# Result rows finished in the rounds of the last layer, and two normalisations taken by halves, in a four-layer graph network

### What does this kernel compute?

```python
def _layernorm(x, axis=-1, eps=1e-05):
    m = jnp.mean(x, axis=axis, keepdims=True)
    v = jnp.var(x, axis=axis, keepdims=True)
    return (x - m) / jnp.sqrt(v + eps)
...
# layer 0: msg = einsum('ei,eio->eo', x[src], weight[etype]);  layer 1: x[src] * e;  layer 2: x[src]
# each: out = segment_sum(msg, dst)
...
# layer 3, per edge (ALPHA = 0.25, C110 = 1/sqrt(3), MUL = 8)
h = jax.nn.relu(edge_feat @ W1 + b1)
w = (h @ W2 + b2).reshape(e, 4, MUL, MUL)
m0 = ALPHA * (jnp.einsum('ei,eio->eo', s_e * sh0[:, None], w_000) + C110 * jnp.einsum('eim,em,eio->eo', v_e, sh1, w_110))
m1 = ALPHA * (jnp.einsum('ei,em,eio->eom', s_e, sh1, w_011) + jnp.einsum('eim,eio->eom', v_e * sh0[:, None, None], w_101))
out0 = segment_sum(m0, dst) + SI_SCALE * (s @ si_w0)
out1 = segment_sum(m1, dst) + SI_SCALE * jnp.einsum('nim,io->nom', v, si_w1)
...
x = _layernorm(x + _L0_gnn_ref(x, L0_gnn_weight, src, dst, edge_type_64), axis=-1)
x = _layernorm(x + _L1_gnn_ref(x, edge_index, edge_weight), axis=-1)
x = _layernorm(x + _L2_gnn_ref(x, edge_index), axis=-1)
x = _layernorm(x + _L3_gnn_ref(x, edge_index, edge_attr_4, edge_attr_32, ...), axis=-1)
```

### What was edited?

In the last layer, from round 17 to round 30, VectorE ends each round by normalising four blocks (`done_sums`, `done_scale`), with ScalarE taking the root (`done_root`) after its four chunks of that round. The 56 blocks finished so are stored behind ScalarE's last chunk, and the eight left are normalised and stored after the last chunk. The normalisations of the second and third layer go by two halves of 32 blocks, each operation over one half; the split of x for the third layer goes by halves too, and TensorE's first count set waits for the first half alone, its third for the second.

```diff
+DONE = 17
+DONE_BLOCKS = 4
...
+    DONE_STEPS, DONE_STD, DONE_READY = AHEAD_STEPS + 4 * len(PARTS), AHEAD_STD + 2 * len(PARTS) + 4, 1 + ROUNDS - AHEAD
+    DONE_TURNS = ROUNDS - 1 - DONE
...
+        cen_done, sq_done_part = [table_out[:, k, 0:SUPER * F].rearrange("p (b f) -> p b f", f=F) for k in range(2)]
...
+            def normalise_halves(l, store):
+                first, last = slice(0, HALF_BLOCKS), slice(HALF_BLOCKS, BLOCKS)
+                act.wait_ge(sq_done, 2 * l + 1)
+                act.activation(sq[:, first, :], cen[:, first, :], ACT.Square).then_inc(sq_done, 1)
+                act.wait_ge(part_sq, LAST_SQ + 2 * l - 1)
+                act.activation(sq[:, last, :], cen[:, last, :], ACT.Square).then_inc(part_sq, 1)
+                act.wait_ge(std_done, 2 * l + 1)
+                act.activation(st2[:, first], st1[:, first], ACT.Sqrt, bias=epsc[:, :], scale=1.0 / F
+                               ).then_inc(std_done, 1)
+                act.wait_ge(part_std, LAST_STD + 2 * l - 1)
+                act.activation(st2[:, last], st1[:, last], ACT.Sqrt, bias=epsc[:, :], scale=1.0 / F
+                               ).then_inc(part_std, 1)
+                if store:
+                    act.wait_ge(x_ready, l + 1)
+                    act.dma_start(node_rows(rows[l + 1]), xn[:, :, :]).then_inc(rows_out[l], 16)
...
-                    normalise(1, store=False)
+                    normalise_halves(1, False)
                     wide_sums(1, COUNT_SETS)
-                    normalise(2)
+                    normalise_halves(2, True)
...
+            def done_root(r, length):
+                act.wait_ge(part_std, r * 2 + (DONE_STD + 1))
+                act.activation(st2[:, 0:length], st1[:, 0:length], ACT.Sqrt, bias=epsc[:, :], scale=1.0 / F
+                               ).then_inc(part_std, 1)
+            def store_done(turns, first, end):
+                act.wait_ge(ahead_ready, DONE_READY + turns)
+                act.dma_start(node_rows(out)[:, first:end, :], xn[:, first:end, :]).then_inc(rows_out[3], 16)
+            def last_layer(wide):
+                hidden_units(0, 0)
+                scale_rows(0, 0, 0)
+                with looped(act, 0, ROUNDS - 1 if wide else DONE) as it:
+                    for s in range(SLOTS):
+                        beside(it * SLOTS + s, s, it)
+                if not wide:
+                    with looped(act, 0, DONE_TURNS) as r:
+                        for s in range(SLOTS):
+                            beside(r * SLOTS + (DONE * SLOTS + s), s, r + DONE)
+                        done_root(r, DONE_BLOCKS)
+                for s in range(SLOTS):
+                    beside(CHUNKS - SLOTS + s, s, ROUNDS - 1, following=s + 1 < SLOTS)
+                if wide:
+                    normalise(3)
+                    act.wait_ge(rows_out[3], 16)
+                else:
+                    most = DONE_TURNS * DONE_BLOCKS
+                    store_done(DONE_TURNS, 0, most)
+                    done_root(DONE_TURNS, BLOCKS - most)
+                    store_done(DONE_TURNS + 1, most, BLOCKS)
+                    act.wait_ge(rows_out[3], 32)
             act.wait_ge(w3_ready, 1)
-            hidden_units(0, 0)
-            scale_rows(0, 0, 0)
-            with looped(act, 0, ROUNDS - 1) as it:
-                for s in range(SLOTS):
-                    beside(it * SLOTS + s, s, it)
-            for s in range(SLOTS):
-                beside(CHUNKS - SLOTS + s, s, ROUNDS - 1, following=s + 1 < SLOTS)
-            normalise(3)
-            act.wait_ge(rows_out[3], 16)
+            regular = is_regular(act)
+            with act.If(regular):
+                last_layer(False)
+            with act.Else():
+                last_layer(True)
...
+                if i in (0, 2):
+                    pe.wait_ge(parts_ready, i // 2 + 1)
...
-                    pe.wait_ge(parts_ready, 1)
...
+            def normalise_halves(l):
+                wide = (SUPER if l == 1 else 4) // 2
+                halves = [slice(0, HALF_BLOCKS), slice(HALF_BLOCKS, BLOCKS)]
+                for h, at in enumerate(halves):
+                    mean = st1[:, at].unsqueeze(2).to_broadcast([P, HALF_BLOCKS, F])
+                    by_quarter = xn[:, at, :].rearrange("p (m g a) f -> p m g (a f)", m=wide, g=4)
+                    link(dve.tensor_tensor(by_quarter, by_quarter, psum[:, 0:4, HALF_BLOCKS * 8 * h:HALF_BLOCKS * 8 * (h + 1)].rearrange(
+                        "p g (m n) -> p m g n", m=wide), ALU.add))
+                    link(dve.tensor_reduce(st1[:, at], xn[:, at, :], AX.X, ALU.add))
+                    link(dve.tensor_scalar(st1[:, at], st1[:, at], 1.0 / F, None, ALU.mult))
+                    dve.tensor_tensor(cen[:, at, :], xn[:, at, :], mean, ALU.subtract
+                                      ).then_inc((sq_done, part_sq)[h], 1)
+                for h, at in enumerate(halves):
+                    if h == 0:
+                        dve.wait_ge(sq_done, 2 * l + 2)
+                    else:
+                        dve.wait_ge(part_sq, LAST_SQ + 2 * l)
+                    dve.tensor_reduce(st1[:, at], sq[:, at, :], AX.X, ALU.add).then_inc((std_done, part_std)[h], 1)
+                for h, at in enumerate(halves):
+                    scale = st3[:, at].unsqueeze(2).to_broadcast([P, HALF_BLOCKS, F])
+                    if h == 0:
+                        dve.wait_ge(std_done, 2 * l + 2)
+                    else:
+                        dve.wait_ge(part_std, LAST_STD + 2 * l)
+                    link(dve.reciprocal(st3[:, at], st2[:, at]))
+                    scaled = dve.tensor_tensor(xn[:, at, :], cen[:, at, :], scale, ALU.mult)
+                    if h == 0:
+                        link(scaled)
+                    else:
+                        scaled.then_inc(x_ready, 1)
...
-                    normalise(1, by_gathers=False)
+                    normalise_halves(1)
                     dve.wait_ge(x_ready, 2)
-                    link(dve.tensor_copy(x_parts[:, :, 0, :], xn[:, :, :]))
-                    link(dve.tensor_tensor(rest, xn[:, :, :], x_parts[:, :, 0, :], ALU.subtract))
-                    link(dve.tensor_copy(x_parts[:, :, 1, :], rest))
-                    link(dve.tensor_tensor(rest, rest, x_parts[:, :, 1, :], ALU.subtract))
-                    dve.tensor_copy(x_parts[:, :, 2, :], rest).then_inc(parts_ready, 1)
+                    for at in (slice(0, HALF_BLOCKS), slice(HALF_BLOCKS, BLOCKS)):
+                        rest_h = rest[:, at, :]
+                        link(dve.tensor_copy(x_parts[:, at, 0, :], xn[:, at, :]))
+                        link(dve.tensor_tensor(rest_h, xn[:, at, :], x_parts[:, at, 0, :], ALU.subtract))
+                        link(dve.tensor_copy(x_parts[:, at, 1, :], rest_h))
+                        link(dve.tensor_tensor(rest_h, rest_h, x_parts[:, at, 1, :], ALU.subtract))
+                        dve.tensor_copy(x_parts[:, at, 2, :], rest_h).then_inc(parts_ready, 1)
                     dve.wait_ge(strip_turned[1], 1)
                     dve.sem_inc(slot_freed, 2 * CHUNKS)
-                    normalise(2, by_gathers=False)
+                    normalise_halves(2)
...
+            def done_sums(r, first, length, added_due):
+                blocks = bass.ds(first, length)
+                cen_r, sq_r = cen_done[:, 0:length, :], sq_done_part[:, 0:length, :]
+                steps = lambda n: r * 6 + (DONE_STEPS + n)
+                dve.wait_ge(added[3], added_due)
+                dve.wait_ge(ahead_ready, r + DONE_READY)
+                dve.scalar_tensor_tensor(cen_r, acc[:, blocks, :], ALPHA, xn[:, blocks, :], ALU.mult, ALU.add
+                                         ).then_inc(part_steps, 1)
+                dve.wait_ge(part_steps, steps(1))
+                dve.tensor_reduce(st1[:, 0:length], cen_r, AX.X, ALU.add).then_inc(part_steps, 1)
+                dve.wait_ge(part_steps, steps(2))
+                dve.tensor_scalar(st1[:, 0:length], st1[:, 0:length], 1.0 / F, None, ALU.mult).then_inc(part_steps, 1)
+                dve.wait_ge(part_steps, steps(3))
+                dve.tensor_tensor(cen_r, cen_r, st1[:, 0:length].unsqueeze(2).to_broadcast([P, length, F]), ALU.subtract
+                                  ).then_inc(part_steps, 1)
+                dve.wait_ge(part_steps, steps(4))
+                dve.tensor_tensor(sq_r, cen_r, cen_r, ALU.mult).then_inc(part_steps, 1)
+                dve.wait_ge(part_steps, steps(5))
+                dve.tensor_reduce(st1[:, 0:length], sq_r, AX.X, ALU.add).then_inc(part_std, 1)
+            def done_scale(r, first, length):
+                dve.wait_ge(part_std, r * 2 + (DONE_STD + 2))
+                dve.reciprocal(st3[:, 0:length], st2[:, 0:length]).then_inc(part_steps, 1)
+                dve.wait_ge(part_steps, r * 6 + (DONE_STEPS + 6))
+                dve.tensor_tensor(xn[:, bass.ds(first, length), :], cen_done[:, 0:length, :],
```

(37 more changed lines are left out.)

### Where does the old version spend its time?

One profiled execution on the slowest core, in us unless ns is written; L12 is line 12 of the kernel. 1 busy time (PEld: TensorE's weight loads), 2 busy tenths in 40 slices (PEclk: granted clock), 3 DMA queues, 4 the chain that ended last, 5 costly groups with the idle time before them and its releaser, 6 DMA issues.

```text
span 5780.4 us, 132909 instructions
## 1 busy us (share of the span) xinstructions
PE 4918.3 (85%) x47121; PEld 3934.1 (68%) x47122; DVE 4332.3 (75%) x8247; ACT 2951.7 (51%) x7177; POOL 4007.1 (69%) x4168
## 2 busy tenths in 40 slices
PE   8788888888888886766777999999999999999997
PEld 4478787877787775443433777777777777777776
DVE  4488888888888884111111899999999999999998
ACT  5555555555555552000001666666666666666664
POOL 0777777777777777777501777777777777777774
PEclk7566665666666666777787787888888888888887
DMA  9754455666566568999996111111111111111111
GB/s 333 290 189 176 176 187 197 209 216 228 206 211 233 205 223 291 364 364 364 340 311 177 27 30 28 28 28 28 30 28 28 28 29 29 28 28 28 28 30 20
DMA packets 596624, 865.48 MB, mean 150 GB/s; under 512 B 170817, under 2 KB 418690, under 8 KB 579458
## 3 DMA queue, kind: packets, MB, share of 16 engines
q1 hardware_dynamic: 363858, 385.79, 21.3%
q10 hardware_dynamic: 99504, 406.06, 18.0%
q0 software_dynamic: 133120, 71.57, 7.3%
HBM read 455.19 MB, written 406.85 MB: 149 GB/s over the span
## 4 chain that ended last, share of the span: by engine, by line
POOL 61%; issue 21%; DMA 9%; PE 5%; DVE 2%; ACT 1%; POOLq 0%; another core or an unknown queue 0%; ACTq 0%; SPq 0%; DVEq 0%
POOL gathered L612 61%; DMA arena<-adj 5%; PE psum L1067 2%; DMA rel_table<-arena 1%; DMA table_out<-adj 1%; PE psum L1039 1%; DMA arena<-counts 1%; PE psum L875 1%; PE psum L933 0%; ACT table_out L664 0%; ACT arena L664 0%; PE psum L902 0%; PE psum L1054 0%; DMA gathered<-rel_table,idx 0%
## 5 line engine op out<-in xcount | busy, mean ns | idle before, releaser
L612 POOL DMA_INDIRECT gathered<-x_rows,idx x2048 | 1944.0, 949 | 909.7 <-issue 624.7
L612 POOL DMA_INDIRECT gathered<-rel_table,idx x2048 | 1997.1, 975 | 637.5 <-issue 634.6
L1157 PE MATMUL psum<-w,arena 65*128 65x256 f32 x4096 | 1202.8, 446 | 1.9 <-DVE arena L1772 1.9
L1157 PEld LDWEIGHTS psum<-w,arena 65*128 65x128 f32 x4096 | 893.1, 226 | 274.7 <-issue 142.7
L720 ACT COPY arena<-psum 128x512 f32<-128x512 f32 x1024 | 602.9, 589 | 855.1 <-PE psum L983 796.9
L933 PE MATMUL psum<-arena 128*128 128x184 f32 x4096 | 891.8, 378 | 7.7 <-DVE acc L1487 7.7
L933 PEld LDWEIGHTS psum<-arena 128*128 128x128 f32 x4096 | 857.5, 236 | 44.5 <-issue 8.3
L933 PE MATMUL psum<-gathered,arena 128*128 128x32 f32 x4096 | 702.5, 343 | 201.9 <-DMA gathered<-rel_table,idx 201.7
L933 PEld LDWEIGHTS psum<-gathered,arena 128*128 128x128 f32 x4096 | 691.6, 267 | 229.8 <-issue 156.0
L834 ACT ACTIVATE arena<-gathered,sh 128x32 f32<-128x32 f32 x2048 | 448.1, 307 | 517.2 <-DMA gathered<-x_rows,idx 517.2
L1772 DVE TENSOR_TENSOR arena<-psum,arena 128x256 f32<-128x256 f32 x1536 | 670.5, 490 | 0.0
(11 more groups left out here) (213 smaller groups left out, 5292.4 us busy)
## 6 DMA issues: line engine op xcount, KB each, us to landing
adj<-arena ACTq DMA_DIRECT2D x128, 2048.0 KB
arena<-adj SPq DMA_DIRECT2D x93, 2048.0 KB, 21.8
counts<-arena ACTq DMA_DIRECT2D x128, 512.0 KB
arena<-counts SPq DMA_DIRECT2D x64, 1024.0 KB, 11.7
arena<-adj SPq DMA_DIRECT2D x40, 1024.0 KB
rel_table<-table_out ACTq DMA_DIRECT2D x32, 1024.0 KB, 9.7
rel_table<-arena ACTq DMA_DIRECT2D x32, 1024.0 KB, 9.9
gathered<-rel_table,idx POOLq DMA_INDIRECT x2048
```

Source lines behind the costliest of these rows:

```text
L612: pool.indirect_dma_start(gathered[:, s, j, :], None, rows[l], bass.IndirectOffsetOnAxis(ap=idx[:, s, j:j + 1], axis=0),).then_inc(rows_in ...
L1157: mm = pe.matmul(pair[g % 2][:, WN * q:WN * q + WN], hidden[:, s % 2, q, P * g:P * g + P], w2[:, :], start=True, stop=True)
```

### How long did it take before?

| what | before |
|---|---|
| median of the runs (lowest to highest) | 5786.74 us (5782.89 to 5788.76) |
| the profiled execution's own time, its span | 5782.22 us, 5780.4 us |
| busy over the span: PE, DVE, ACT, POOL | 85%, 75%, 51%, 69% |
| busy in the last layer's stretch 4660 to 5720 us (1060 us): PE, PEld, DVE, ACT, POOL | 990.1, 776.5, 987.4, 697.6, 798.6 us |
| granted clock of TensorE in that stretch | 0.81 |
| third layer's split of x: three casts and two subtractions over 128x2048 | 3 x 1.23 us and 2 x 2.29 us |
| VectorE operation over 128x128, 128x256, 128x512, 128x2048 elements, float32 | 0.29, 0.42, 0.68, 2.29 us |
| second and third layer's normalisation, VectorE idle for ScalarE's square and root | 3.9 us and 0.8 us, both layers together |

### What happened to the run time?

The kernel now needs 1.1% more time.

| what | before | changed |
|---|---|---|
| median (lowest to highest), runs on the same chip | 5786.81 us (5782.63 to 5790.14), 10 runs | 5843.1 us (5834.94 to 5872.92), 8 runs |
| ratio to before, 95% interval | | 1.0109 [1.0093, 1.0124] |
| span of the profiled execution | 5780.4 us | 5843.2 us |
| mean of 13 rounds, from VectorE's last add of round 17 to that of round 30 | 80.4 us | 85.5 us |
| last add of the last layer, to the end of the span | 5756.76, 23.6 us | 5833.94, 9.3 us |

The rows of the last add are 5756.76 and 5833.94 us, its span's end less that is the tail. The round's mean is (5670.85 - 4625.90)/13 before and (5739.02 - 4627.53)/13 after, by the starts of the second row of each such add.

What follows compares the result with a forecast made beforehand. The prediction took GpSimd to set the last layer's pace, the other engines following closely. Root stalls of +56 us less 21 us of savings gave +35 us, so 5822 us, range 5770 to 5855.

Steps and rivals of the forecast that it cites:

- Who sets the pace: Last layer: GpSimd sets the pace, 25 chunks in 500 us, waiting for nothing but its own issue.
- 2 to 2.5 us of slack: Last layer: what TensorE (0.5 us a chunk) and VectorE (0.6 us) have spare in a round of 80 us.
- The stall: Last layer's round end: ScalarE's root delays its copy from 4563.3 to about 4569.2 us, some 6 us, with TensorE waiting.
- the 2 us a round that the prediction let the round win back: Last layer: of the 6 us delay in each round, about 2 us are won back.
- 14 x 4 = 56: Last layer's 14 rounds with the root: each loses about 4 us, about 56 us together.
- 15 us at the end: After the last chunk: only eight blocks, about 4 us, and a shorter store remain; about 15 us saved.
- 2 us by the halves: Normalisation by halves: hides some of the 3.9 and 0.8 us ScalarE waits, lengthens passes; about 2 us net saved.
- 4 us by the earlier first count set: First count set: starts after half of the 8.3 us of splitting, 4 us saved.
- +56 - 21 = +35 us: Whole kernel: 56 us lost in 14 last-layer rounds against 21 us saved; 35 us slower.
- The strongest case against the forecast: Last layer: TensorE and VectorE win each stall back, the 21 us stand alone, 5766 us; faster by over 0.2%: 0.22.

### Why was the prediction right, and the term that it left out?

**What happened.** The kernel became 56 us slower, 5843.1 against 5786.8 us, because ScalarE waits for VectorE at the root and so holds TensorE. ScalarE's order puts the root of the four blocks between the round's last one-hot and the next copy of turned edges. VectorE begins the sums only after its own last add of the round, and ScalarE is at the root well before: in one trace stretch of 500 us it stood idle there six times, 57.3 us in all. TensorE needs the copy for its hidden units, and has the second group of edge weights queued behind them. Cause and size are shown by runs: with the sums taken one chunk earlier, and all the work kept, the kernel took 5770.1 us, 73 us less than the changed kernel; with the root of the rounds left out and VectorE's work kept in place it took 5771.2 us; and a bare wait of ScalarE for VectorE's last add, put into the kernel before, made that 5834.0 us instead of 5788.7.

**Who sets the pace.** The prediction read from GpSimd's waits that the gathers set 80 us a round and that the other engines have 2 to 2.5 us of slack. The pace held, and the slack was larger than read: with the root of the rounds left out, 3.2 us stood between VectorE's last add and its next chunk's first product in the round looked at (0.1 to 0.7 us before), and the rounds stayed at 80.3 us against 80.4. With the sums one chunk earlier they took 80.3 us too, and VectorE's wait for edge weights fell from 14.6 to 2.1 us in 500 us. GpSimd's pace is seen in its starts and not in its share of busy time: a gather is shown busy for 0.94 us, and they start 1.25 us apart (500 us for 400). The Trainium skill, page "Perfetto Trace Analysis", section "GPSIMD Engine Instruction", advises to time that engine's instructions by the spacing of their starts and not by the reported duration; this trace agrees, 0.94 against 1.25 us.

**The stall.** Predicted: the copy 2.7 us behind the end of VectorE's last add, some 6 us later than before. Measured: 2.7 us behind it (5144.45 against 5141.72 us), and counted from start to start 3.0 us behind the add where it was 3.0 to 3.2 us ahead. The pair of rows from which the prediction took this (4563.31 and 4566.30 us) is that of the next chunk and not of the round's end, where the copy and the add stand at 4543.37 and 4546.54 us; the distance is nearly the same. Over the 14 rounds TensorE's wait for the copy is in the rows of the copy's line, the kernel before (4600 to 5700 us) first and then the changed one (4600 to 5760 us), as time and number of waits:

```profile
  PE psum L1148: 28.0, 30
```

```profile
  PE psum L1204: 81.6, 14
```

81.6/14 = 5.8 us each. Before, the many short waits added up to 28.0 us, 2.0 us a round; in the changed kernel those are gone. So the 2 us a round that the prediction let the round win back are real, and leave 53.6 us of added waiting, where the prediction had 14 x 4 = 56.

**The term that it left out.** The rounds cost more than that: from the end of round 16 to the last add the changed kernel took 5833.94 - 4546.37 = 1287.6 us, the one before 5756.76 - 4546.54 = 1210.2 us, 77.4 us more. Of these 66.5 us are in thirteen rounds (5.1 us each and not 4), 9.0 us in the stretch from there to the last add, and 1.8 us in round 17, in front of the first root; the two kernels whose rounds have no such stall took 3.8 and 3.9 us more in round 17 than the kernel before, so those 1.8 us are not the stall's, and their cause is open. TensorE in this stretch, the kernel before first (length, then busy time and number of instructions of PE, PEld, DVE, ACT and POOL, the granted clock, the DMA engines' share and GB/s):

```profile
4546.54:5756.76 1210.22, 1124.00 (x4564) 885.54 (x4562) 1121.95 (x2586) 784.57 (x2256) 884.29 (x933) 0.82 0.14 27
```

```profile
4546.37:5833.94 1287.57, 1147.29 (x4566) 896.32 (x4564) 1151.38 (x2699) 787.66 (x2272) 884.37 (x933) 0.78 0.14 26
```

TensorE was idle for 86.2 us before and for 140.3 us after, 54.1 us more, and busy for 23.3 us more with the same matmuls: 77.4 us. The sum of the prediction had the first part (56 us) and nothing for the second. Right behind the wait the clock is low: the four hidden-unit matmuls there took 2.07 us at a granted clock of 0.50, which is 1.2 GHz, and 1.97 to 2.14 us behind all fourteen waits; before, behind the same copy, they took 1.07 to 1.22 us at 1.00, which is 2.4 GHz. That is some 0.9 us a round, or about 13 of the 23.3 us. The rest is not tied to the stall: with the sums one chunk earlier, and so without it, TensorE was busy for 16.8 us more than before in the thirteen rounds (992.98 against 976.23 us, at 0.80 against 0.82), and the rounds were no longer, as its idle time took it up. In the changed kernel TensorE's time is full, and there it counts. No run held the clock fixed, so this part is read from rows and not shown by an experiment. The Trainium skill, page "TensorE: Matmul & The Clock Gate", section "HAM oscillation — how this bites in real kernels", says that a wait inside a loop can let the clock fall, so that the next stretch of matmuls starts slow, in every turn; the 2.07 against 1.18 us behind a long and a short wait agree with it.

**What was won.** Predicted 15 us at the end, 2 us by the halves, 4 us by the earlier first count set: 21 us. Measured: the tail behind the last add went from 23.6 to 9.3 us, 14.4 less; with the halves alone the kernel took 5781.6 us against 5788.7, 7 us less (interval 2 to 12), and the traces show 5.1 and 1.4 us for its two parts, of which the counts stage gave 1 to 2 us back. So 19 to 21 us, and 77.4 us less that is 56 to 58 us, near the measured loss of 56. This sum takes the halves from their own runs: between the two traces, whose spans differ by 62.8 us, they don't show, since the changed kernel's reached the second layer's first sum 5.2 us later. That stretch differs so from execution to execution: the kernel before with the bare wait in its last layer, the same up to there, reached that sum 6.8 us later. The prediction's +56 - 21 = +35 us missed by the matmul time that it had put at nothing.

**The other side.** The strongest case against the forecast was that there is true slack behind GpSimd's pace, so that each stall is won back in its round and the savings stand alone, at 5766 us. It did not come about in the changed kernel; without the stall, in the kernel with the earlier sums, the time is near it: 5770.1 us. The slack was enough for VectorE's work; it was not enough for a queue that stands still.

### What carries over to other kernels?

Before an instruction that waits for another engine is put into an engine's fixed order, compare two times of the trace: when the engine would get there, and when the other has its result. If the first is earlier, everything queued behind starts only after the other's result, and what that costs is how long the next engines then stand: here ScalarE stood 9.8 us in one round and TensorE 5.6 us. The fix was to start the producer one chunk sooner, which turned +1.1% into -0.35% with the same work. Slack read from waits covers added work, but a stall of TensorE must be priced with the slower matmuls behind it.

### What did the runs show of the hardware beyond what was expected?

A single wait of ScalarE for VectorE's last add, put into each of the last rounds of the kernel before with no instruction of work, made the rounds 3.5 us longer. TensorE's wait for the copy behind it was 3.4 us in some rounds and 5.0 in others, 4.1 us on average, although a round of the kernel before held about 2 us of other waits for the copy that could be won back. Over thirteen rounds TensorE was idle for 27.9 us more and busy for 17.3 us more, 45.2 us together; the granted clock was 0.79 there against 0.82. Behind this wait too the four hidden-unit matmuls took 1.97 to 2.07 us in thirteen of the fourteen rounds, at a granted clock of 0.50, instead of 1.07 to 1.22 us. How much of the 17.3 us the wait itself brought no run shows, as TensorE's busy time rose by 16.8 us also in the kernel with the earlier sums, which had no such wait.
